# Other engine orders, other places of idle products, and a transpose in place of a product with the identity

**Profile.** The page is one execution under the profiler, slowest core; times in us unless marked ns, Lnnn a source line. Parts: engine busy times, 40 slices in busy tenths (PEclk is TensorE's granted clock), DMA queues, the critical chain, the costliest instruction groups (busy, mean ns, idle before and its releaser), DMA issues.

```text
span 245.1 us, 8421 instructions; the slowest of 8 cores (241.3 to 245.1 us)
## 1 busy us (share of the span) xinstructions
PE 215.3 (88%) x3654; PEld 162.6 (66%) x3654; DVE 159.0 (65%) x340; ACT 114.6 (47%) x202; POOL 23.6 (10%) x32
## 2 busy tenths in 40 slices
PE   3999996866959997998988798899999999999994
PEld 2868873734737876874775345567666888688882
DVE  2789869673555557838785733442425779889985
ACT  2557865772424247283686347657694023200000
POOL 8000001332020000000029600000000000000000
PEclk9999999997685599999999979999999999999999
DMA  5999800000000000000000000000000000000022
GB/s 136 261 241 310 267 7 3 3 5 5 3 3 5 3 5 4 3 0 3 0 3 3 3 3 3 3 4 3 3 3 0 3 1 0 3 0 0 6 82 86
DMA packets 6755, 9.04 MB, mean 37 GB/s; under 512 B 1540, under 2 KB 5440, under 8 KB 6464
## 3 DMA queue, kind: packets, MB, share of 16 engines
q1 hardware_dynamic: 6272, 8.23, 11.6%
q10 hardware_dynamic: 288, 0.26, 0.3%
q0 software_dynamic: 160, 0.02, 0.1%
HBM read 7.46 MB, written 1.05 MB: 35 GB/s over the span
## 4 chain that ended last, share of the span: by engine, by line
PE 74%; DVE 9%; ACT 8%; issue 6%; DMA 1%; ACTq 0%; DVEq 0%
PE ps L937 35%; PE ps L1266 4%; PE ps L1250 3%; ACT probs L594 3%; PE ps L960 3%; PE ps L1002 3%; DVE lm L861 3%; PE ps L1133 3%; PE ps L1148 3%; PE ps L1159 2%; DVE cm L813 2%; PE ps L1078 2%; PE ps L1239 2%; PE ps L1246 2%; PE ps L1049 2%
## 5 line engine op out<-in xcount | busy, mean ns | idle before, releaser
L937 PE MATMUL ps<-w_h,s_h 128*128 128x512 f32 (+1 forms) x136 | 48.5, 357 | 0.3 <-PE ps L1266 0.3
L937 PE MATMUL ps<-w_h,s_l 128*128 128x512 f32 (+1 forms) x136 | 47.0, 346 | 0.0
L937 PE MATMUL ps<-w_l,s_h 128*128 128x512 f32 (+1 forms) x136 | 46.9, 345 | 0.0
L861 DVE TENSOR_REDUCE lm<-ps 128x4 bf16<-128x1024 f32 (+1 forms) x24 | 27.9, 1219 | 19.3 <-PE ps L1215 19.3
L678 DVE SCALAR_TENSOR_TENSOR res<-ps,gates,res 128x256 f32<-128x256 f32 x64 | 30.7, 483 | 4.4 <-PE ps L937 1.0
L937 PEld LDWEIGHTS ps<-w_h,s_h 128*128 128x128 f32 x136 | 26.1, 192 | 4.5 <-issue 0.8
L594 ACT ACTIVATE probs<-ps 128x768 f32<-128x768 f32 x32 | 23.9, 815 | 10.4 <-PE ps L1250 10.4
L433 POOL TENSOR_TENSOR w_l<-w_raw,w_h 128x512 fp32r<-128x512 f32 (+1 forms) x14 | 17.6, 1283 | 115.5 <-ACT w_h L472 92.1
L937 PEld LDWEIGHTS ps<-w_l,s_h 128*128 128x128 f32 x136 | 26.0, 192 | 3.1
L937 PEld LDWEIGHTS ps<-w_h,s_l 128*128 128x128 f32 x136 | 26.0, 191 | 3.0
L660 DVE TENSOR_TENSOR s_l<-ps,s_h 128x512 fp32r<-128x512 f32 x16 | 10.8, 689 | 16.1 <-ACT s_h L463 15.9
(11 more groups left out here) (200 smaller groups left out, 380.5 us busy)
## 6 DMA issues: line engine op xcount, KB each, us to landing
w_raw<-in_w_all SPq DMA_DIRECT2D x2, 1024.0 KB, 13.7
w_raw<-in_w_all SPq DMA_DIRECT2D x2, 512.0 KB, 7.4
res<-in_x_nat SPq DMA_DIRECT2D x2, 512.0 KB, 10.4
out<-res SPq DMA_DIRECT2D x8, 128.0 KB, 1.8
w_raw<-in_w_all SPq DMA_DIRECT2D x2, 256.0 KB, 6.2
w_raw<-in_w_all SPq DMA_DIRECT2D x4, 128.0 KB, 6.1
fo<-in_x_chan SPq DMA_DIRECT2D x1, 512.0 KB, 8.2
fo<-in_x_chan ACTq DMA_DIRECT2D x2, 128.0 KB, 2.9
```

The lines of the kernel that those rows point to most:

```text
L861: v.tensor_reduce(dst, src, AX.X, ALU.max).then_inc(free_of(phase, i, s), 1)
L937: o = pe.matmul(dst, lhs[a](k), rhs[b](k), start=n == 0, stop=n == len(terms) - 1)
```

**Starting point.**

| what | before |
|---|---|
| median of 3 runs | 248.0 us (247.03 to 258.46) |
| the profiled execution | 246.91 us, span of its slowest core 245.1 us |
| TensorE, VectorE, ScalarE, GpSimd busy | 88%, 65%, 47%, 10% of the span |
| chain that ended last | PE 74%, DVE 9%, ACT 8%, issue 6% |
| mean granted clock of the eight cores | 0.937 to 0.972 |
| idle products (L960) | 60, 16.9 us busy (they overlap) |

**Computes.**

```python
x = x + window_attention(group_norm(x))       # cosine logits + 16*sigmoid(bias), masked, softmax, output product
t = tokens(x)                                 # (32, 256, 256)
t = t + causal_attention(layer_norm(t))       # 16 heads of 16, softmax, output product
y = layer_norm(t)
gates = softmax(einsum('bsh,eh->bse', y, gate_w) + gate_b)
top_gates, top_idx = top_k(gates, 2)
expert_out = einsum('bsh,eoh->bseo', y, expert_w) + expert_b
t = t + (take_along_axis(expert_out, top_idx) * top_gates).sum(axis=2)
```

**Patch.** Three of the engines' lists are replaced by other orders of the same phases; GpSimd's and the DMA queue's stay. `FILL` goes from 60 idle products in 23 places to 67 in 27, and the phase E1c uses a transpose where it used a product with the identity. In the lists below each engine shows the stretch to the end of the window attention's first values, and TensorE its last part too.

```diff
 "tensor":
-        G2a.0 G2b.0 G3a.0 G3b.0 G3e.0 G2a.1 T1.0 G2b.1 T2.0 G3c.0 G3d.0 G3a.1 G3b.1 G3c.1 T3.0 G3d.1 G4q.0 T6.0 G4k.0 M0.0 M1.0
-        Mr0.0 G4q.1 Ws1.0 M2.0 G4k.1 Ws0.0 M0.1 M3.0 M1.1 Wv0.0 Mr1.0 M2.1 Ws2.0 Mr0.1 B.0 Wv1.0 Ws3.0 Ws0.1 M3.1 Wv3.0 Wt0.0 Mr1.1
-        Wt1.0 Ws3.1 Wv2.0 WOt0.0 Ws2.1 Wt3.0 Wt2.0 WOp0.0 WOt1.0 Ws1.1 Wv3.1 WOp1.0 Wv0.1 Wv1.1 Wv2.1 Wt1.1 Wt0.1 Wt3.1 Wt2.1 WOt0.1
...
+        G2a.0 G2b.0 G3a.0 G3b.0 G3e.0 G3c.0 G2a.1 G2b.1 T1.0 G3d.0 G3a.1 T2.0 G3b.1 G3c.1 G4q.0 T3.0 G4k.0 T6.0 G3d.1 M0.0 M1.0
+        Mr0.0 M2.0 G4q.1 Ws1.0 Ws0.0 G4k.1 Wv1.0 M0.1 Wv0.0 M3.0 M1.1 Wt1.0 B.0 Mr1.0 Mr0.1 M2.1 Ws2.0 Ws3.0 M3.1 Wt0.0 Mr1.1 Ws0.1
+        Ws3.1 Wv3.0 Wv2.0 Ws2.1 Wt3.0 WOt0.0 Wt2.0 Ws1.1 Wv0.1 WOt1.0 WOp0.0 WOp1.0 Wv3.1 Wv1.1 Wv2.1 Wt1.1 Wt3.1 Wt2.1 Wt0.1 L1t0.0
...
-        E1c.0 X0.0 LOp2.1 X1.0 X2.0 X3.0 X4.0 E1a1.1 E1a0.1 X5.0 E2t.0 E1b.1 X6.0 E1c.1 X0.1 X1.1 X7.0 X2.1 X3.1 E2s.0 X4.1 E2t.1
-        X5.1 X6.1 E2s.1 X7.1
+        LOt2.1 X1.0 LOp2.1 X2.0 X3.0 X4.0 E1a0.1 E1a1.1 X5.0 E1b.1 E2t.0 X6.0 E1c.1 X0.1 X7.0 E2t.1 X1.1 X2.1 E2s.0 X3.1 X4.1 X5.1
+        X6.1 E2s.1 X7.1
 "scalar":
-        G2b.0 P2.0 G2c.0 G3a.0 G3b.0 T2.0 G2b.1 G2c.1 G3c.0 G3d.0 G3a.1 G3n.0 T2x.0 G3b.1 G3c.1 G3d.1 G4q.0 G4k.0 G3n.1 Mr0.0 P3.0
-        G4o.0 G4q.1 Ws1.0 G4k.1 Ws0.0 P4.0 G4o.1 Wv0.0 Mr1.0 Ws2.0 Mr0.1 P6.0 Wv1.0 Ws3.0 Ws0.1 Wv3.0 Mr1.1 Ws3.1 Wv2.0 WOt0.0 Ws2.1
...
+        G2b.0 P2.0 G2c.0 G3a.0 G3b.0 G2b.1 G3c.0 G3d.0 G2c.1 T2.0 G3n.0 G3a.1 G3b.1 T2x.0 G3c.1 G4q.0 G4k.0 G3d.1 G3n.1 G4o.0 P4.0
+        P3.0 Mr0.0 G4q.1 Ws1.0 Ws0.0 G4k.1 Wv1.0 Wv0.0 Mr1.0 Mr0.1 Ws2.0 Ws3.0 G4o.1 Mr1.1 Ws0.1 Ws3.1 Wv3.0 Wv2.0 Ws2.1 WOt0.0
...
 "vector":
-        G1.0 G2a.0 G2b.0 P1h.0 P1.0 G3x0.0 P2.0 G1.1 G2a.1 T1.0 G3x1.0 G3a.0 G2b.1 G3b.0 G3x0.1 G3x1.1 T2.0 G3c.0 G3d.0 G3n.0 G3a.1
-        G3m.0 G3b.1 T3.0 G3c.1 G3d.1 G3n.1 G4b.0 T5.0 M0.0 M1.0 G3m.1 M2.0 G4b.1 Ws1.0 Ws0.0 M0.1 M3.0 M1.1 M2.1 Ws2.0 B.0 R.0 R.1
...
+        G1.0 G2a.0 P1h.0 G2b.0 P1.0 G3x0.0 G3x1.0 P2.0 G1.1 G2a.1 G2b.1 G3a.0 G3x0.1 G3b.0 G3c.0 T1.0 G3d.0 G3n.0 G3x1.1 T2.0 G3m.0
+        G3a.1 T3.0 G3b.1 G4b.0 G3c.1 T5.0 M0.0 G3d.1 G3n.1 M1.0 G3m.1 M2.0 G4b.1 Ws1.0 Ws0.0 M0.1 M3.0 M1.1 Wt1.0 B.0 M2.1 R.0 M3.1
...
@@ -108,7 +108,7 @@
 
 
 
-FILL = {("G2a", 1): 2, ("G3c", 0): 6, ("G3b", 1): 1, ("T6", 0): 2, ("M0", 0): 4, ("Mr0", 0): 9, ("Ws1", 0): 2, ("M0", 1): 4, ("M3", 0): 3, ("Wv0", 0): 2, ("Mr1", 0): 2, ("Ws0", 1): 3, ("Wt2", 1): 1, ("L1t1", 0): 1, ("L2q", 0): 2, ("L1t0", 1): 3, ("LM1a", 0): 4, ("LM2c", 0): 1, ("S12", 0): 1, ("LM1b", 1): 2, ("V10", 0): 2, ("LM2r", 0): 2, ("LOt2", 1): 1}
+FILL = {("T1", 0): 2, ("T2", 0): 1, ("G3d", 0): 1, ("G3c", 1): 3, ("G4k", 0): 1, ("Mr0", 0): 3, ("G4q", 1): 1, ("M2", 0): 5, ("M0", 1): 3, ("Ws2", 0): 2, ("Ws3", 0): 1, ("Ws0", 1): 1, ("Mr1", 1): 7, ("Wv2", 0): 2, ("WOp1", 0): 1, ("L1t0", 0): 4, ("L1t0", 1): 3, ("LM1a", 0): 6, ("S10", 0): 2, ("S12", 0): 2, ("LM1b", 1): 4, ("V10", 0): 6, ("S23", 0): 2, ("S10", 1): 1, ("S22", 1): 1, ("V20", 1): 1, ("E1b", 0): 1}
 
 SPOT = {}
 
@@ -1307,8 +1307,7 @@
 
                     taken(pe, "E1b", i)
                     for t in range(NT):
-                        o = pe.matmul(bank(phase, i)[:, EXPERTS * t:EXPERTS * t + EXPERTS], lg[i][:, P * t:P * t + P], ident[0:EXPERTS, 0:EXPERTS],
-                                      start=True, stop=True)
+                        o = pe.transpose(bank(phase, i)[:, EXPERTS * t:EXPERTS * t + EXPERTS], lg[i][:, P * t:P * t + P], ident[0:EXPERTS, 0:EXPERTS])
                     o.then_inc(full_of(phase, i), 1)
                 if phase == "E2t":
```

More of the change, by code:

```diff
@@ L73 @@
     "tensor": """
-        G2a.0 G2b.0 G3a.0 G3b.0 G3e.0 G2a.1 T1.0 G2b.1 T2.0 G3c.0 G3d.0 G3a.1 G3b.1 G3c.1 T3.0 G3d.1 G4q.0 T6.0 G4k.0 M0.0 M1.0
-        Mr0.0 G4q.1 Ws1.0 M2.0 G4k.1 Ws0.0 M0.1 M3.0 M1.1 Wv0.0 Mr1.0 M2.1 Ws2.0 Mr0.1 B.0 Wv1.0 Ws3.0 Ws0.1 M3.1 Wv3.0 Wt0.0 Mr1.1
-        Wt1.0 Ws3.1 Wv2.0 WOt0.0 Ws2.1 Wt3.0 Wt2.0 WOp0.0 WOt1.0 Ws1.1 Wv3.1 WOp1.0 Wv0.1 Wv1.1 Wv2.1 Wt1.1 Wt0.1 Wt3.1 Wt2.1 WOt0.1
-        L1t0.0 L1t1.0 WOt1.1 WOp0.1 WOp1.1 L2q.0 L2k.0 L1t0.1 L1t1.1 LM1a.0 LM1b.0 L2q.1 LM1c.0 L2k.1 LM2a.0 L2v.0 LM1r.0 LM2b.0
@@ L78 @@
-        LM1a.1 L2v.1 S10.0 LM2c.0 S11.0 S12.0 LM2a.1 LM1b.1 LM1c.1 V10.0 V11.0 S13.0 LM1r.1 LM2r.0 V12.0 S20.0 V13.0 S21.0 LM2b.1
-        LT1.0 V20.0 V21.0 S22.0 S23.0 LM2c.1 LOt1.0 V22.0 V23.0 S10.1 LT2.0 S11.1 S12.1 LM2r.1 V10.1 V11.1 LOt2.0 S13.1 LOp1.0
-        LOp2.0 S20.1 V12.1 V13.1 S21.1 S22.1 LT1.1 V20.1 S23.1 LOt1.1 V21.1 E1a1.0 E1a0.0 V22.1 V23.1 LOp1.1 LT2.1 E1b.0 LOt2.1
-        E1c.0 X0.0 LOp2.1 X1.0 X2.0 X3.0 X4.0 E1a1.1 E1a0.1 X5.0 E2t.0 E1b.1 X6.0 E1c.1 X0.1 X1.1 X7.0 X2.1 X3.1 E2s.0 X4.1 E2t.1
@@ L82 @@
-        X5.1 X6.1 E2s.1 X7.1
+        G2a.0 G2b.0 G3a.0 G3b.0 G3e.0 G3c.0 G2a.1 G2b.1 T1.0 G3d.0 G3a.1 T2.0 G3b.1 G3c.1 G4q.0 T3.0 G4k.0 T6.0 G3d.1 M0.0 M1.0
+        Mr0.0 M2.0 G4q.1 Ws1.0 Ws0.0 G4k.1 Wv1.0 M0.1 Wv0.0 M3.0 M1.1 Wt1.0 B.0 Mr1.0 Mr0.1 M2.1 Ws2.0 Ws3.0 M3.1 Wt0.0 Mr1.1 Ws0.1
+        Ws3.1 Wv3.0 Wv2.0 Ws2.1 Wt3.0 WOt0.0 Wt2.0 Ws1.1 Wv0.1 WOt1.0 WOp0.0 WOp1.0 Wv3.1 Wv1.1 Wv2.1 Wt1.1 Wt3.1 Wt2.1 Wt0.1 L1t0.0
+        WOt1.1 L1t1.0 WOt0.1 WOp1.1 WOp0.1 L2q.0 L2k.0 L1t0.1 L1t1.1 LM1a.0 LM1b.0 L2q.1 LM1c.0 L2k.1 LM2a.0 L2v.1 LM1r.0 LM2b.0
@@ new lines @@
+        LM1a.1 L2v.0 LM2c.0 S10.0 S11.0 S12.0 LM2a.1 LM1b.1 LM1c.1 V10.0 LM2r.0 S13.0 V11.0 LM1r.1 V12.0 S20.0 V13.0 S21.0 LM2b.1
+        LT1.0 V20.0 V21.0 S22.0 S23.0 S10.1 V22.0 V23.0 LM2c.1 S11.1 LT2.0 LM2r.1 LOt1.0 V10.1 S12.1 LOp1.0 LOt2.0 V11.1 S13.1
+        LOp2.0 S20.1 V12.1 V13.1 S21.1 V20.1 LT1.1 S22.1 E1a0.0 E1a1.0 V21.1 LOt1.1 S23.1 V22.1 E1b.0 V23.1 LOp1.1 LT2.1 E1c.0 X0.0
+        LOt2.1 X1.0 LOp2.1 X2.0 X3.0 X4.0 E1a0.1 E1a1.1 X5.0 E1b.1 E2t.0 X6.0 E1c.1 X0.1 X7.0 E2t.1 X1.1 X2.1 E2s.0 X3.1 X4.1 X5.1
@@ L83 @@
+        X6.1 E2s.1 X7.1
     """,
     "scalar": """
-        G2b.0 P2.0 G2c.0 G3a.0 G3b.0 T2.0 G2b.1 G2c.1 G3c.0 G3d.0 G3a.1 G3n.0 T2x.0 G3b.1 G3c.1 G3d.1 G4q.0 G4k.0 G3n.1 Mr0.0 P3.0
-        G4o.0 G4q.1 Ws1.0 G4k.1 Ws0.0 P4.0 G4o.1 Wv0.0 Mr1.0 Ws2.0 Mr0.1 P6.0 Wv1.0 Ws3.0 Ws0.1 Wv3.0 Mr1.1 Ws3.1 Wv2.0 WOt0.0 Ws2.1
-        WOt1.0 Ws1.1 Wv3.1 Wv0.1 Wv1.1 L1n.0 Wv2.1 L1y.0 WOt0.1 L1t0.0 WOt1.1 L1t1.0 L1n.1 L2q.0 L1y.1 L1t0.1 L1t1.1 L2k.0 L2q.1
-        L2k.1 L2o.0 L2v.0 LM1r.0 P5.0 L2v.1 S10.0 S11.0 S12.0 Q1a.0 S13.0 LM2r.0 LM1r.1 S20.0 Q1b.0 S21.0 L2o.1 Q2a.0 S22.0 S23.0
@@ L89 @@
-        LOt1.0 Q2b.0 S10.1 S11.1 S12.1 LOt2.0 LM2r.1 Q1a.1 S13.1 S20.1 Q1b.1 E1n.0 S21.1 S22.1 E1y.0 S23.1 LOt1.1 E1a0.0 Q2a.1 Q2b.1
-        E1a1.0 E1b.0 LOt2.1 E1c.0 E1n.1 E1y.1 E1a1.1 E1a0.1 E2t.0 E1b.1 E1c.1 E2t.1
+        G2b.0 P2.0 G2c.0 G3a.0 G3b.0 G2b.1 G3c.0 G3d.0 G2c.1 T2.0 G3n.0 G3a.1 G3b.1 T2x.0 G3c.1 G4q.0 G4k.0 G3d.1 G3n.1 G4o.0 P4.0
+        P3.0 Mr0.0 G4q.1 Ws1.0 Ws0.0 G4k.1 Wv1.0 Wv0.0 Mr1.0 Mr0.1 Ws2.0 Ws3.0 G4o.1 Mr1.1 Ws0.1 Ws3.1 Wv3.0 Wv2.0 Ws2.1 WOt0.0
+        Ws1.1 WOt1.0 Wv0.1 Wv3.1 Wv1.1 Wv2.1 L1n.0 L1y.0 WOt1.1 L1t0.0 WOt0.1 L1t1.0 L1n.1 L2q.0 L1y.1 L1t0.1 L1t1.1 L2k.0 L2o.0
@@ L91 @@
+        P5.0 L2q.1 P6.0 L2k.1 L2o.1 L2v.1 LM1r.0 L2v.0 S10.0 S11.0 S12.0 LM2r.0 S13.0 LM1r.1 Q1a.0 S20.0 Q1b.0 S21.0 Q2a.0 S22.0
+        S23.0 S10.1 Q2b.0 S11.1 LOt1.0 LM2r.1 S12.1 LOt2.0 Q1a.1 S13.1 S20.1 Q1b.1 E1n.0 S21.1 E1y.0 S22.1 E1a0.0 E1a1.0 S23.1
+        LOt1.1 Q2a.1 Q2b.1 E1b.0 E1c.0 LOt2.1 E1n.1 E1y.1 E1a0.1 E1a1.1 E2t.0 E1b.1 E1c.1 E2t.1
     """,
     "vector": """
-        G1.0 G2a.0 G2b.0 P1h.0 P1.0 G3x0.0 P2.0 G1.1 G2a.1 T1.0 G3x1.0 G3a.0 G2b.1 G3b.0 G3x0.1 G3x1.1 T2.0 G3c.0 G3d.0 G3n.0 G3a.1
@@ L94 @@
-        G3m.0 G3b.1 T3.0 G3c.1 G3d.1 G3n.1 G4b.0 T5.0 M0.0 M1.0 G3m.1 M2.0 G4b.1 Ws1.0 Ws0.0 M0.1 M3.0 M1.1 M2.1 Ws2.0 B.0 R.0 R.1
-        Ws3.0 M3.1 Wt0.0 Ws0.1 Wt1.0 Ws3.1 WOt0.0 Wt3.0 Wt2.0 Ws2.1 WOp0.0 WOt1.0 Ws1.1 WOp1.0 L1n.0 Wt0.1 Wt1.1 Wt3.1 Wt2.1 WOt0.1
-        L1t0.0 WOt1.1 WOp0.1 L1t1.0 WOp1.1 L1n.1 L2b.0 L1t0.1 L1t1.1 LM1a.0 LM1b.0 LM1c.0 LM2a.0 L2b.1 LM2b.0 LM1a.1 LM2c.0 LM2a.1
-        LM1b.1 LM1c.1 LM2b.1 LT1y.0 LM2c.1 LOt1.0 LT2y.0 LOt2.0 LOp1.0 LOp2.0 E1n.0 LT1y.1 LOt1.1 E1a0.0 E1a1.0 LT2y.1 LOp1.1 LOt2.1
@@ L98 @@
-        E1c.0 LOp2.1 X0.0 E1n.1 X1.0 X2.0 X3.0 E1a1.1 E1a0.1 X4.0 X5.0 X6.0 E2l.0 E1c.1 X0.1 X1.1 X7.0 X2.1 X3.1 E2y.0 X4.1 E2l.1
+        G1.0 G2a.0 P1h.0 G2b.0 P1.0 G3x0.0 G3x1.0 P2.0 G1.1 G2a.1 G2b.1 G3a.0 G3x0.1 G3b.0 G3c.0 T1.0 G3d.0 G3n.0 G3x1.1 T2.0 G3m.0
+        G3a.1 T3.0 G3b.1 G4b.0 G3c.1 T5.0 M0.0 G3d.1 G3n.1 M1.0 G3m.1 M2.0 G4b.1 Ws1.0 Ws0.0 M0.1 M3.0 M1.1 Wt1.0 B.0 M2.1 R.0 M3.1
+        Wt0.0 Ws3.0 Ws2.0 R.1 Ws3.1 Ws0.1 Wt3.0 WOt0.0 Wt2.0 Ws1.1 WOt1.0 Ws2.1 WOp0.0 WOp1.0 L1n.0 Wt2.1 Wt3.1 Wt0.1 Wt1.1 WOt1.1
@@ L99 @@
+        L1t0.0 WOt0.1 L1t1.0 WOp1.1 WOp0.1 L1n.1 L2b.0 L1t1.1 L1t0.1 LM1a.0 LM1b.0 LM1c.0 LM2a.0 L2b.1 LM2b.0 LM1a.1 LM2c.0 LM2a.1
+        LM1b.1 LM1c.1 LM2b.1 LT1y.0 LM2c.1 LT2y.0 LOt1.0 LOt2.0 LOp1.0 LOp2.0 E1n.0 LT1y.1 E1a0.0 E1a1.0 LOt1.1 LOp1.1 LT2y.1 E1c.0
```

(1 more changed line is left out.)

**After the run.** The edit cost 2.2% of the run time.

The changed kernel takes 253.85 us (median, 252.69 to 254.58) against 248.84 us (median of the kernel before, runs beside it among them): the ratio is 1.0217, with a 95% interval of 1.0109 to 1.0325. So it is slower beyond the noise, and whether by more than 2% the interval leaves open. I had forecast 246.2 us, a little faster. The spans of the eight cores tell the same: 248.7 to 250.9 us in the changed kernel, 241.3 to 245.1 us in the one before.

The account below looks back on a forecast made before the run. TensorE was taken to bound most of the kernel (busy 88% of the span), with waits for VectorE and ScalarE in the window and causal attention. The terms summed to some 1.5 us less; forecast 246.2 us, range 241.0 to 250.5.

Parts of the forecast that it names:

- The transposes: Logits' eight products become transposes: about 0.5 us gained per pair, 1 us in all.
- The start: Ahead of the third tile's projection, six idle products (1.40 us) go; pair 1's later normalisation gives part back: 0.5 to 1 us gained.
- The added idle products: Idle products rise from 60 to 67, fewer in the window attention, more behind it: 1 us lost.
- the strongest way to a slower kernel: Window attention: five fewer idle products, clock low through 40 us, about 251.5 us; chance 0.10 for slower by over 2%.
- The orders in the middle: Middle of the kernel: 1 us gained, mainly because the bias product no longer stands between the first value products.
- The clock: From the window attention: about 18 us at the lower level, worth 9 us at most; share expected to stay about the same.
- The rival: Window attention: clock falls earlier, some 20 us more at the lower level, about 251.5 us; 0.10 for slower by over 2%.

**Why the prediction was wrong.**

The kernel became 2.2% slower (253.85 us against 248.84 us, ratio 1.0217), where 246.2 us and a range of 241.0 to 250.5 us were forecast. The main cause is that the new orders make TensorE wait for its own instructions in the window attention: its idle times that end 2.2 to 3.0 us after a 16 KB transfer of instructions begins rose from 6.0 to 12.1 us there, while that stretch became 5.8 us longer and everything else in the kernel came out at about nothing (-1.1, +0.8 and -0.5 us). The new orders bunch the short products. The instructions come in blocks of some 125 matmul records and their weight loads; in five kernels of nearly the same products, a block there that TensorE got through in under 3 us was followed by a pause in 213 of 214 cases, and the changed kernel has 48 such blocks on its eight cores, where the kernel before had 36.

- **The transposes, 1 us gained: right, and somewhat too small.** The logits' two steps took 1.02 and 0.98 us of the chain that ended last and take 0.34 us each, 1.3 us less.
- **The start, 0.5 to 1 us gained, mainly by six idle products that go: right in size.** Up to the first q/k transpose TensorE needs 29.2 us in place of 30.3. Neither half did it alone: with the new orders and the idle products of before it needed 30.8 us, with the old orders and the new idle products 31.3.
- **The added idle products, 1 us lost: not shown by itself.** Behind the first causal maxima they take 5.3 us in place of 2.7, and that stretch is still 0.5 us shorter, 1.3 us of transposes included. The seven that look worst, ahead of the transposes of pair 1's last window maxima, are nearly free as things stand: without them the kernel took 253.03 us, 0.8 us less, and the clock was then low for 30.7 us in place of 20.5. That fewer idle products can cost clock I had named only as the strongest way to a slower kernel.
- **The orders in the middle, 1 us gained, mainly by a bias product that no longer stands between the first value products: this is the step that failed.** The window attention became 5.8 us longer. With the new orders alone, and the idle products and logits as before, it took 67.6 us, against 61.7 in the kernel before, and the kernel took 258.88 us. The forecast knew waits for VectorE's maxima and ScalarE's exponentials there and nothing else. It has no term for the pauses of 1 to 1.7 us that the profile puts on no engine, which stood in the trace of before as well, and so it priced them as if no order would change them. They do change. With 64 instructions put in at the start they stayed at the same counts from the start of the program and cut other phases; with 512 instructions left out of the window attention the changed kernel took 246.71 us, 7.1 us less for 2.6 us of work. What the bias product's new place gained by itself was not measured.
- **The clock, its share as before: right for this kernel.** The lower level (1.2 GHz) holds for 20.5 us of the window attention in both, by the median of the cores. The rival, a clock that falls earlier and stays low, is not what made the kernel slower. Its price was also added up wrongly: 20 us at 0.2 us each are 4.0 us, which makes 250.2 us from the forecast or 252.0 us from the kernel before, and not 251.5. In other mixtures of orders and products the clock did get worse: with the old orders and the new products the kernel took 255.20 us with 30.7 us at that level.

Open: the pauses are placed by where the blocks of instructions end, and their length goes with how little time the block took, but no order's pauses were forecast before its run. With the 512 instructions left out of both kernels, 246.71 against 242.10 us remain, and it is not shown how much of that is clock (17.1 against 10.2 us at the lower level) and how much pauses (7.6 against 5.5 us). Nor is it shown why the kernel before became 5.9 us faster by that cut, 3.3 us more than its work, with only 0.5 us fewer pauses. The 0.8 us between the last value product and the first causal maxima was not pursued.

**What to carry to other kernels.**

In a stretch of many short products, count instructions as well as time. Two blocks of instructions (some 250 matmul and weight-load records each) never began to arrive less than 3.2 us apart in the window attention, so the 32 value products of one phase (64 matmul records and 64 weight loads, half a block) cost by my estimate at least 1.6 us, and not the 0.8 us in which the array can do them (L1148 x64 in the chain of the kernel before: 0.78 us). Before reordering phases, put the pauses of "issue" beside the instruction transfers. If they coincide, see how long each block takes: those under 3 us ended in a pause, those over 4 us seldom did. What follows from that, to mix long products and short ones within every block and not to bunch them, was not tried as a change of its own. Leaving out instructions can gain more than their busy time (7.1 us for 2.6 us here). And take orders and the places of idle products as one set: the new orders with the old idle products (258.88 us) and the old orders with the new ones (255.20 us) were both slower than the two together (253.85 us).

**What the runs showed of the hardware.**

- TensorE's instructions came in blocks of 16 KB on a DMA queue of their own, 30 in a run (28 with 512 instructions fewer), each of 0.9 to 1.8 us. In the window attention no two began less than 3.2 us apart in any of the eight kernels (median 3.9 us before, 4.2 us after). Of TensorE's idle times there, all 431 of over 0.3 us that end at an instruction without a semaphore to wait for ended 2.17 to 2.96 us after a block's transfer began. The Trainium skill, "Runtime: NRT & Kernel Launch", section "Instruction fetch mechanics", says that an engine's instruction memory is refilled in 16 KiB blocks of 256 instructions, fetched while the page before runs, and that the cost of crossing a boundary is "mostly hidden". The block size agrees with the trace (16384 bytes, and pauses only at multiples of some 250 matmul and weight-load records and some semaphores). The hiding does not hold here: 6.0 us of pauses before and 12.1 us after are in plain view.
- In the kernel before the clock began to fall in the 10 us in which TensorE is least busy (5.81 us): the granted clock is 0.92 there, and 0.74 and 0.60 in the next two. Twice the pauses did not give more of the lower clock, though (20.5 us in both kernels), so that pauses of this length lower it is not shown.
- A transpose in f32 of 8 rows leaves one record where the product with the identity leaves two, and takes a third of the time (0.34 us against 1.02 us for four).
